# Reloads of operand sums at a layer change, split by row group

### What is the reference?

```python
x = layernorm(x + attention(x))      # gated linear attention, 16 heads, state 64x64 per head
u = silu((x @ w1.T) * s1) * ((x @ w2.T) * s2)     # 1024 -> 4096
u = gelu((u @ h1.T) * s1h)                         # 4096 -> 4096
u = gelu((u @ h2.T) * s2h)                         # 4096 -> 4096
x = layernorm(x + (u @ w3.T) * s3)                 # 4096 -> 1024
```

### What does the change do?

The wait on the even buffer ahead of the reloads asks for seven spills of this layer change instead of eight, so that it no longer includes the spill of m = 14. The four reloads carry row groups 0 to 13; after all four are issued, the queue waits for the spill of m = 14, and four further DMAs bring row group 14 (128 KB each). Each product's wait counts both.

```diff
                     for m in range(15):
                         q.wait_ge(v_th, 16 * k + m + 1)
                         q.dma_start(out=spd[k, :, m, :], in_=unit(10 + m % 2)).then_inc(d_sp[m % 2], 16)
-                    q.wait_ge(d_sp[0], 16 * 8 * (k + 1))
+                    q.wait_ge(d_sp[0], 16 * (8 * k + 7))
                     q.wait_ge(d_sp[1], 16 * 7 * (k + 1))
                     G = tb * NG + 16 * li + 15
                     for j, (o, done) in enumerate(((T4, 1), (T3, 2), (T7, 4), (T6, 5))):
                         q.wait_ge(p_pr, NP * G + done)
-                        q.dma_start(out=place(PLACE[NEXT[kind], tb][o], 0, 15),
-                                    in_=spd[k, :, :, j * 512:(j + 1) * 512]).then_inc(d_rl[j], 16)
+                        q.dma_start(out=place(PLACE[NEXT[kind], tb][o], 0, 14),
+                                    in_=spd[k, :, 0:14, j * 512:(j + 1) * 512]).then_inc(d_rl[j], 16)
+                    q.wait_ge(d_sp[0], 16 * 8 * (k + 1))
+                    for j, o in enumerate((T4, T3, T7, T6)):
+                        q.dma_start(out=opnd(NEXT[kind], tb, o, 14),
+                                    in_=spd[k, :, 14, j * 512:(j + 1) * 512]).then_inc(d_rl[j], 16)
...
                             if c == 0 and k > 2:
-                                t.wait_ge(d_rl[k - 3], 16 * (2 * tb + (1 if kind == "h2" else 2)))
+                                t.wait_ge(d_rl[k - 3], 32 * (2 * tb + (1 if kind == "h2" else 2)))
```

### Where does the old version spend its time?

The page is one execution under the profiler, slowest core; times in us unless marked ns, Lnnn a source line. Parts: engine busy times, 40 slices in busy tenths (PEclk is TensorE's granted clock), DMA queues, the critical chain, the costliest instruction groups (busy, mean ns, idle before and its releaser), DMA issues.

```text
span 2661.3 us, 33208 instructions; the slowest of 8 cores (2647.2 to 2661.3 us)
## 1 busy us (share of the span) xinstructions
PE 2530.4 (95%) x12368; PEld 1145.1 (43%) x12368; DVE 1224.2 (46%) x1763; ACT 511.4 (19%) x777; POOL 208.7 (8%) x389
## 2 busy tenths in 40 slices
PE   6999999999999979999979999999999899999885
PEld 2444444444444434444433444444444344444332
DVE  2554664344444444444435653344444444444447
ACT  3233223121111111111111221111111111111111
POOL 2000000100000000000000001000000000000000
PEclk9999999999999989999999999999999999999988
DMA  9434553736556685566585566345655845544852
GB/s 154 82 57 72 98 133 64 122 61 115 100 107 116 116 188 100 104 118 117 98 182 118 119 127 105 70 89 110 119 111 98 187 113 118 119 99 102 184 131 72
DMA packets 118301, 298.77 MB, mean 112 GB/s; under 512 B 8704, under 2 KB 47744, under 8 KB 117632
## 3 DMA queue, kind: packets, MB, share of 16 engines
q0 software_dynamic: 63504, 205.55, 46.6%
q1 hardware_dynamic: 54640, 91.10, 10.7%
HBM read 458.09 MB, written 44.04 MB: 189 GB/s over the span
## 4 chain that ended last, share of the span: by engine, by line
PE 84%; DMA 8%; SPq 3%; DVE 3%; issue 1%; ACT 1%; POOL 0%; DVEq 0%; ACTq 0%; POOLq 0%
PE PS L666 56%; PE PS L539 17%; SPq L394 3%; PE PS L503 3%; DMA R<-spd 3%; PE PS L520 2%; DMA R<-x1d 2%; PE PS L511 2%; DMA spd<-R 1%; PE PS L614 1%; DMA R<-wT 1%; PE PS L580 1%; PE PS L577 1%; PE PS L529 1%; DMA PB<-x1d 1%
## 5 line engine op out<-in xcount | busy, mean ns | idle before, releaser
L666 PE MATMUL PS<-R,PB 128*128 128x512 bf16 x5712 | 1250.2, 380 | 27.0 <-DMA R<-spd 14.5
L666 PEld LDWEIGHTS PS<-R,PB 128*128 128x128 bf16 x5712 | 559.8, 98 | 708.0 <-issue 40.7
L666 PE MATMUL PS<-R 128*128 128x512 bf16 x1072 | 244.6, 386 | 27.4 <-DMA R<-spd 27.1
L666 PE MATMUL PS<-X1T,PB 128*128 128x512 bf16 x1136 | 254.4, 382 | 13.9 <-DMA X1T<-spd 12.4
L881 DVE TENSOR_TENSOR TMPA<-TMPA,PS 128x512 f32<-128x512 f32 x72 | 49.5, 688 | 447.1 <-PE PS L666 447.1
L539 PE MATMUL PS<-X1T,PB 128*128 128x512 bf16 x1024 | 223.6, 379 | 0.8 <-DVE R L764 0.8
L539 PE MATMUL PS<-PB 128*128 128x512 bf16 x1024 | 221.3, 379 | 0.3 <-DMA PB<-x1d 0.3
L666 PEld LDWEIGHTS PS<-X1T,PB 128*128 128x128 bf16 x1136 | 111.5, 98 | 150.6 <-issue 19.2
L666 PEld LDWEIGHTS PS<-R 128*128 128x128 bf16 x1072 | 106.1, 99 | 160.1 <-issue 38.5
L1158 ACT ACTIVATE TP<-TMPA,CFS 128x512 bf16<-128x512 f32 x128 | 92.4, 722 | 419.2 <-DVE TMPA L881 232.3
L539 PEld LDWEIGHTS PS<-PB 128*128 128x128 bf16 x1024 | 100.1, 98 | 121.6 <-issue 1.3
(11 more groups left out here) (146 smaller groups left out, 1890.6 us busy)
## 6 DMA issues: line engine op xcount, KB each, us to landing
PB<-h2p POOLq DMA_DIRECT2D x96, 512.0 KB, 12.0
PB<-h1p POOLq DMA_DIRECT2D x92, 512.0 KB, 12.8
PB<-w POOLq DMA_DIRECT2D x64, 512.0 KB, 6.3
spd<-R SPq DMA_DIRECT2D x60, 512.0 KB, 9.8
R<-spd SPq DMA_DIRECT2D x14, 1920.0 KB, 34.3
R<-h1p POOLq DMA_DIRECT2D x36, 512.0 KB, 11.0
R<-h2p POOLq DMA_DIRECT2D x32, 512.0 KB, 10.1
PB<-w3p POOLq DMA_DIRECT2D x24, 512.0 KB, 12.2
```

The costliest lines, as they stand in the source:

```text
L666: mm = t.matmul(bank, unit(u, c * 128, 128), opnd(kind, tb, o, c), start=(c == 0 and k < 3), stop=(c == 15), skip_group_check=True)
```

### How long did it take before?

| what | value |
|---|---|
| the profiled execution's time | 2662.95 us |
| its span (slowest core) | 2661.3 us |
| spans of all cores | 2647.2 to 2661.3 us |
| PE busy | 2530.4 us (95%) |
| DVE busy | 1224.2 us (46%) |
| ACT busy | 511.4 us (19%) |
| chain that ended last: PE | 84% |
| chain: `SPq L394` (issue of the reloads) | 3% |
| chain: `DMA R<-spd` (the reloads) | 3% |
| chain: `DMA spd<-R` (the spills) | 1% |
| spill `spd<-R`, x60, 512 KB, issue to landing | 9.8 us |
| reload `R<-spd`, x14, 1920 KB, issue to landing | 34.3 us |

### What was expected?

TensorE was taken to bound the kernel, idling about 64 us at the four layer changes. Gains of 0 to 2 us at changes to h2 and 2 to 3 us each at those to w3, about 6 us, gave 2656 against 2661 us, range 2630 to 2682.

### Did it help?

The kernel now needs 1.3% more time.

The changed kernel took 2694.29 to 2703.85 us in four runs, against 2660.47 and 2665.92 us for the undisturbed ones of before: a ratio of 1.0134, with a 95% interval of 1.0098 to 1.0169. It is slower by 1.3%, some 36 us. The profiled execution took 2703.85 us, with a span of 2701.5 us on its slowest core and spans of 2675.4 to 2701.5 us over the cores.

What follows compares the result with a forecast made beforehand.

Steps and rivals of the forecast that it cites:

- T4's piece then lands near the end of them, 2 to 6 us later than T4 landed before: At each layer change, T4's small transfer lands near the end of the reloads, 2 to 6 us later than T4 before.
- the first waiting product: At the layer changes, T4's product, said to wait first and now to need a piece issued after T6's bulk.
- The end hardly moves: At the changes to h2, T3, T7 and T6 follow T4 without their waits, so only 0 to 2 us are gained.
- So I expect the last reload about 3 to 6 us earlier at each change: At each layer change, the last reload comes about 3 to 6 us earlier, through more bandwidth or better packet overlap.
- ten microseconds: Ahead of the first reload, the last spill's landing, 10.57 us, is taken away; this gain was said not to come whole.
- The residual rows come a little earlier, 2 to 3 us each: At the changes to w3, the residual rows loaded behind the reloads come 2 to 3 us earlier each.
- The rival named: At each change, nothing lands earlier and four products run after 1002: some 8 us lost, about 2693 us; no separate chance given.

### Why was the prediction wrong?

**The main cause.** The changed kernel is 1.3% slower because the product of T4 now waits until the last large reload has landed. T4 is the first, in the order of use, of the four operands that come back from DRAM at a layer change (T4, T3, T7, T6). Its row groups 0 to 13 come in the first large reload, the bulk; its row group 14 is sent by a small transfer that SyncE issues behind the bulks of all four operands. So on the slowest core four products run behind the last landing at the first change, where there had been one. Holding T4's product back in the old kernel until all reloads had landed, with no transfer changed, gave the same 1.0130 (1.0105 to 1.0156) as the change gave (1.0134); moving the small transfers forward in the changed kernel brought it back to 1.0015 (1.0003 to 1.0027).

**The arithmetic at the first change, on the slowest core.** Before, the product of T6, the only one left, started at 1002.27 us and the next group of products 3.45 us later, at 1005.72. After, T4's started at 1003.74 and the next group, behind all four, at 1019.31: 15.57 us. That is 12.12 us lost. Counted from the issue of the last spill (the last store of old sums to DRAM, at 943.22 and 947.65 us), the wait ended at 56.09 instead of 59.05 us: 2.96 us won. The balance of 9.16 us is what the stretch between the first spills of the two layers grew by (405.57 to 414.73). Over the four changes it is 9.2 + 12.8 + 13.0 + 0.9 = 35.8 us. As a mean over the eight cores it is 11.9 + 7.8 + 10.9 + 4.3 = 34.9 us, so how this core's loss falls on the single changes is in part its own.

**The step that failed: "T4's piece then lands near the end of them, 2 to 6 us later than T4 landed before".** The prediction called T4 the first waiting product, and forecast that its small transfer (the piece) would cost it little. It wasn't waiting, at any of the four changes, on any of the eight cores: its reload was in 25.1 us behind the last spill's issue at the latest, and T1's product, which runs ahead of it, ends at some 30 us. At the first change of the slowest core its reload landed 12.7 us after its issue, at 966.7 us, 23.5 us behind the spill's issue, and its product ran straight behind T1's; the wait of 12.01 us was T3's. After the change T4 was whole 56 us behind the spill's issue, 32 us later, not 2 to 6. Over eight cores and four changes T4 was whole 22.7 us behind that issue before and 55.0 after. The sums of waits that the prediction was built on name a line and a tensor and not the product; that T4 was the waiter stands in none of them. The timeline, with 16 matmuls to a product, would have shown it.

**"The end hardly moves" at the changes from h1 to h2** (0 to 2 us gained) hung on that step. Measured: 9.2 and 13.0 us lost on the slowest core, 11.9 and 10.9 as a mean of the eight.

**"So I expect the last reload about 3 to 6 us earlier at each change".** This failed as well: it came no earlier. As a mean over eight cores and four changes the reloads were set off 8.8 us sooner, and the last one landed 56.1 us behind the last spill's issue in both kernels. (T6's bulk alone, by then 128 KB smaller, landed 3.2 us earlier, at 52.9; the small transfers behind it filled that up.) The 2.96 us won above are those of one core, whose last landing at that change, 58.9 us, had been the latest of the eight before (the others 52.9 to 58.2). With the small transfers moved forward it was 56.1 us again. The reason that the prediction named for getting less than ten microseconds, DMA engines that are already full while the spill lands, fits: in the 11 us behind the last spill's issue at the first change the cores moved 188 GB/s as a mean before and 192 after, at shares of 1.05 and 1.02, though a reload was now queued there. With the small transfers left out altogether the kernel was faster by 0.17% (0.03 to 0.32), some 4.5 us over four changes; it also moved 0.5 MB less at each, worth 2.3 us by an estimate, at the 227 GB/s that the kernel before moved behind the spill's landing, so no run shows a gain of the early start by itself.

**"The residual rows come a little earlier, 2 to 3 us each", at the changes from h2 to w3.** These are the input rows that w3's result is added to, loaded behind the reloads. They did not, taken together: the first load of residual rows landed 1.2 us later at the first of these changes and 1.1 us earlier at the second (means of eight cores, counted from the last spill's issue: 58.0 to 59.2 and 57.5 to 56.4 us). What shrank was TensorE's wait for sums that hang on those rows, from 10.3 to 3.4 us on the slowest core, because TensorE itself arrived later. In the old kernel with T4 held, where no transfer was changed, it fell to 2.2 us just so. That such waits had stood there anyway goes with the smaller loss at these changes (7.8 and 4.3 us against 11.9 and 10.9); that they are its whole reason is not shown.

**The rival named, 8 us lost at each change and 2693 us, had the mechanism**: nothing lands earlier, and all four products run behind the last landing. Measured were 8.7 us a change as a mean of the eight cores, and about 2699 us. It did not foresee that the changes to h2 would lose more than those to w3.

The Trainium skill ("DMA: Bandwidth & Descriptors", section "Queues, rings and completion order") says that on each DMA engine the descriptors of a queue are consumed in ring order. The landings in the trace agree: T6's bulk, issued at 969.43 us, landed 33.3 us later at 1002.7, and T4's small transfer, issued behind it, at 1003.6.

### What carries over to other kernels?

When a transfer is split so that most of it can go sooner, the consumer waits for the part that goes last: place that part in the queue by who needs it first, not by when its data is ready. In this kernel the order of the reloads was worth more than their start: one product held until the last landing moved the time by 1.3%, and a start 8.8 us sooner did not move the last landing at all. And find which instruction waits, by counting instructions in the timeline, before a sum is built on a total of waits.

### What did the runs show of the hardware?

- **An issue can take most of a transfer's time.** In the changed kernel the reload of T6 (1792 KB in rows of 1 KB), with three others ahead of it, took SyncE 23.73 us to issue and 33.3 us from issue to landing; T4's, of the same size and the first of the four, took 0.51 us to issue. The small transfers behind T6's in the program left only at 993.26 us, when its issue had ended. The Trainium skill ("DMA: Bandwidth & Descriptors", section "Issuing engines are not separate DMA queues") says that the issuing time is usually small relative to the DMA itself; this trace differs, with 24 of 33 us.
- **The same small transfer takes longer the more is queued ahead of it.** T4's 128 KB took 10.3 us from issue to landing behind the tail of the four bulks, and 28.6 us when issued early, right behind two of them, of which 8.13 us were the issue.
- **The granted clock follows the gap.** In the changed kernel the stretch of 21 us without matmuls shows a granted clock of 0.62, and 0.50 (1.2 GHz) over its last 13 us; with matmuls running again it was back at 1.00 (2.4 GHz) from 1009 us on. The 64 matmuls behind the gap took 15.74 us, where 64 at full clock took 13.98 (the kernel before, at 2103.40 us): 1.8 us. Before, the 16 matmuls of T3 behind their wait of 12.01 us took 5.82 us instead of 3.61, 2.2 us, so at this change the clock is not what made the difference.
- **Cores moved data at two rates, one of each in a pair.** In the 11 us behind the last spill's issue at the first change, one core of each pair (0 and 1, 2 and 3, 4 and 5, 6 and 7) moved 175 to 187 GB/s and the other 197 to 210, in all five profiled executions, and which of the two it was changed between executions. So the rate of one core in one execution does not compare with that of another core in the next.
